# Three expert layers of a vision tower: the order of the first blocks, the place of the first weights, and where the results are fetched and added

## The chip, the cores and the metric

The kernel is one program on one core of a Trainium2 chip. TensorE multiplies matrices, VectorE and ScalarE work on tiles, GpSimd (POOL in the profile) and SyncE (SP) issue most of the transfers between DRAM and SBUF. The metric is the time of one execution in microseconds on the device, as the median of three runs; one more execution was profiled and gave the trace.

## The reference

Four images of 256 tokens with 192 channels pass through a patch embedding and four layers. What matters here are the three feed-forward layers with experts. In moe1 and moe3 each token goes to the two best of eight experts, in the Switch layer to the best of sixteen with a limit of 64 tokens per image and expert:

```python
top_w, top_i = jax.lax.top_k(probs, K)
top_w = top_w / (jnp.sum(top_w, axis=-1, keepdims=True) + 1e-09)
hidden = jax.nn.gelu(jnp.einsum('ecd,edh->ech', padded, w1) + b1[:, None, :], approximate=False)
out = jnp.einsum('ech,ehd->ecd', hidden, w2) + b2[:, None, :]
expert_out = out[se, pos] * pw[:, None]
final = jnp.zeros((T, D), x.dtype).at[pt].add(expert_out)
...
h = h + _L1_ffn_ref(_layernorm(h, axis=-1), ...)
```

Here `padded` holds each expert's tokens and `pw` the weight of a token for its expert. The Switch layer has relu and one expert per token, moe3 silu and a layer norm with a scale and a shift of its own.

## The kernel before

The program is a row of stages; every stage is a block of one instruction list per engine, and all engines meet at its end. The residual `c.H` holds 1024 tokens as 8 tiles of 128 rows and 192 columns. All numbers are fp32.

An expert layer takes three stages. The *route stage* (`route_top2`, `switch_route`) writes the normed rows to DRAM (`write_rows`, tensor `token_rows`), computes the logits, and sorts the pairs of token and expert into at most 23 blocks of 128 rows with one expert each. GpSimd then fetches the rows of blocks 0 and 1 with indirect transfers. The *experts' stage* (`experts_in_blocks`, from line 2045) runs over the blocks. GpSimd first fetches blocks 2 to 7, then, whenever a block is done, scatters its rows to `returned_rows` in DRAM (line 2079) and fetches the block eight ahead. SyncE reads the expert's number and loads its second weights (`w2`, 576 KB, line 2090) into a ring of four buffers. VectorE copies the expert's first weights out of a resident tile `c.wres` (`experts_w` in the profile, line 2189) into a ring of three. TensorE transposes the rows, two blocks at a time (`turn`, lines 2101 to 2103), computes the first product (`hidden`, lines 2117 and 2122) and the second (`outputs`, line 2132). ScalarE copies the transposed rows to SBUF (`take_rows`) and applies the activation. VectorE takes the output from PSUM (lines 2200 and 2204). TensorE's order is written out by hand: turn blocks 0 and 1, turn blocks 2 and 3, then per block the first product, on every second block the turn of the next pair, and the second product of the block before.

The *third stage* (`norm_and_turn` behind moe1 and Switch, `hand_out` behind moe3) waits for the scatters, loads the results of two tiles at a time from `returned_rows` on SyncE (`Returned.load`, line 2022: for each of four pairs of tiles one load per expert of a token), and VectorE adds them to the residual with `scalar_tensor_tensor`, weighted by the gates (line 2223 in moe1 and moe3, line 2427 in Switch). Behind moe1 and Switch a layer norm follows pair by pair, with the square root on ScalarE, and test-time training or attention after it. Behind moe3 two stores of 4 tiles each end the program.

The first weights of moe1 are loaded in its route stage, by SyncE and ScalarE (`load_moe1`, `load_moe1_rest`); those of Switch and moe3 are loaded in stages well ahead of their route. The last work before moe1 is a Nystrom attention; one of its stages (`nystrom_invert`) inverts small matrices by iteration and has no instruction on SyncE.

## Time and profile before

| what | us |
|---|---|
| median of three runs without a profile (1263.51 to 1264.08) | 1263.88 |
| the profiled execution, in all | 1266.35 |
| its span, first to last instruction | 1264.6 |
| route stage of moe1 (540 to 572) | 32.0 |
| experts' stage of moe1 (572 to 696) | 124.0 |
| third stage of moe1 (696 to 716) | 20.0 |
| experts' stage of Switch (834 to 959) | 125.0 |
| third stage of Switch (959 to 973.5) | 14.5 |
| route stage of moe3 (1100 to 1127) | 27.0 |
| experts' stage of moe3 (1127 to 1250.7) | 123.7 |
| last stage (1250.7 to 1264.6) | 13.9 |

The stage limits are read from the timeline to about half a microsecond. In a timeline row the first number is the start from the span's beginning, the second the length of that instruction or run of instructions; the brackets give the idle time ahead of it and what ended that. PEq, SPq and the like are an engine's sequencer: an engine that idled for "PEq L110" waited at the end of a stage. A row of transfers gives the median time from the issue to the landing, that is until the semaphore is raised. "PEclk" is the granted clock of TensorE as a share of 2.4 GHz.

### The profile page before, as it was taken

To read this page: it belongs to the slowest core of one execution; us is meant where nothing else is said; L and a number is where in the kernel's file an instruction comes from. 1 tells how busy PE (TensorE), PEld (TensorE's weight loads), DVE (VectorE), ACT (ScalarE), POOL (GpSimd) and SP (SyncE) were. 2 spreads that over 40 slices of the span, in tenths; PEclk is the share of its full clock that TensorE was granted. 3 is DMA by queue.
4 is the path that set the end of the run, shared out by engine and by line. 5 is a ranking of instruction groups with operands and counts; after the bars stand their busy time and mean duration, and the time that the engine had idled before them with its cause. 6 is when DMAs were issued, how large, how long until landed. Compare 5 with 4: busy or idle time off the path is not lost. (4 is left out here: it accounts for less than half of the span.)

```text
span 1264.6 us, 21987 instructions
## 1 busy us (share of the span) xinstructions
PE 1034.8 (82%) x8683; PEld 814.6 (64%) x8683; DVE 523.3 (41%) x1276; ACT 370.3 (29%) x854; POOL 286.4 (23%) x324
## 2 busy tenths in 40 slices
PE   7788888798998999846998489649994899639993
PEld 7566475554657889736997254539992455529993
DVE  0483774454145367541221561532225154541222
ACT  0434534223333422213433221212221244403320
POOL 1100695311002000223542000034422000133431
PEclk9888988799997799857999599659996989659997
DMA  9500000000000000095752591035542500134552
GB/s 367 160 1 1 0 1 1 3 1 1 1 0 2 3 3 4 2 227 163 237 170 83 118 203 29 25 101 172 162 136 70 112 1 1 49 101 126 173 158 95
DMA packets 44357, 103.17 MB, mean 82 GB/s; under 512 B 6624, under 2 KB 25120, under 8 KB 44128
## 3 DMA queue, kind: packets, MB, share of 16 engines
q1 hardware_dynamic: 31408, 77.59, 21.5%
q0 software_dynamic: 7248, 16.03, 4.8%
q10 hardware_dynamic: 5600, 8.15, 2.3%
q8 instruction: 70, 1.15, 0.4%
q14 instruction: 31, 0.25, 0.1%
HBM read 90.25 MB, written 11.50 MB: 80 GB/s over the span
## 5 line engine op out<-in xcount | busy, mean ns | idle before, releaser
L2132 PE MATMUL psum<-moe_w,moe_hidden 128*128 128x192 f32 x552 | 99.4, 331 | 0.0
L248 PE MATMUL psum<-ident,normed 128*96 128x128 f32 (+1 forms) x168 | 34.9, 337 | 78.1 <-DVE normed L239 64.6
L2132 PEld LDWEIGHTS psum<-moe_w,moe_hidden 128*128 128x128 f32 x552 | 88.6, 190 | 2.9
L248 PEld LDWEIGHTS psum<-ident,normed 128*96 128x96 f32 (+1 forms) x168 | 20.8, 154 | 90.5 <-DVE normed L239 49.4
L2079 POOL DMA_INDIRECT returned_rows<-moe_rows,moe_goes_to x46 | 46.7, 1015 | 133.0 <-DVE moe_rows L2204 69.0
L2117 PE MATMUL psum<-moe_rowsT,moe_w 128*128 128x128 f32 x552 | 71.4, 280 | 0.0
L2117 PEld LDWEIGHTS psum<-moe_rowsT,moe_w 128*128 128x128 f32 x552 | 69.6, 197 | 0.3
L2175 ACT ACTIVATE moe_hidden<-psum,moe_w 128x128 f32<-128x128 f32 x138 | 38.1, 375 | 59.8 <-PE psum L2122 59.8
L1748 POOL DMA_INDIRECT moe_rows<-token_rows,moe_source x46 | 45.7, 993 | 32.4 <-issue 25.0
L2132 PE MATMUL psum<-switch_w,switch_hidden 128*128 128x192 f32 x276 | 49.7, 331 | 0.0
L2189 DVE COPY moe_w<-experts_w 128x1158 f32 (+1 forms) x46 | 35.0, 762 | 27.4 <-issue 16.8
L230 ACT ACTIVATE rstd<-mv,eps 128x2 f32<-128x2 f32 x56 | 16.2, 294 | 102.6 <-DVE mv L224 102.6
L2132 PEld LDWEIGHTS psum<-switch_w,switch_hidden 128*128 128x128 f32 x276 | 44.3, 190 | 1.5
L2122 PE MATMUL psum<-moe_rowsT,moe_w 64*128 64x128 f32 x552 | 43.4, 290 | 0.0
L2204 DVE TENSOR_SCALAR moe_rows<-psum 128x192 f32<-128x192 f32 x23 | 8.2, 357 | 84.7 <-PE psum L2132 84.7
L2204 DVE TENSOR_SCALAR switch_rows<-psum 128x192 f32<-128x192 f32 x23 | 8.2, 358 | 84.4 <-PE psum L2132 84.4
L2170 ACT ACTIVATE switch_hidden<-psum 128x384 f32<-128x384 f32 x46 | 20.1, 488 | 78.2 <-PE psum L2122 78.2
L2200 DVE TENSOR_TENSOR moe_rows<-psum,moe_b 128x192 f32<-128x192 f32 x23 | 8.2, 358 | 83.4 <-PE psum L2132 83.4
L2170 ACT ACTIVATE moe_hidden<-psum 128x384 f32<-128x384 f32 x46 | 20.1, 488 | 72.6 <-PE psum L2122 72.6
L2101 PE MATMUL psum<-ident,moe_rows 128*128 128x128 f32 x46 | 15.0, 326 | 31.9 <-DMA moe_rows<-token_rows,moe_source 17.0
L2079 POOL DMA_INDIRECT returned_rows<-switch_rows,switch_goes_to x23 | 24.5, 1064 | 68.7 <-DVE switch_rows L2204 68.7
L2781 DVE TENSOR_REDUCE att_negmax<-psum 128x4 f32<-128x1024 f32 x24 | 29.2, 1222 | 24.3 <-PE psum L2723 16.3
(487 smaller groups left out, 2346.1 us busy)
## 6 DMA issues: line engine op xcount, KB each, us to landing
moe_w<-moe_w_dram SPq DMA_DIRECT2D x46, 576.0 KB, 3.9
switch_w<-switch_w_dram SPq DMA_DIRECT2D x23, 576.0 KB, 3.9
experts_w<-moe_w_dram SPq DMA_DIRECT2D x2, 2304.0 KB, 15.1
experts_w<-switch_w_dram SPq DMA_DIRECT2D x1, 4608.0 KB, 25.5
experts_w<-switch_w_dram SPq DMA_DIRECT2D x3, 1536.0 KB, 38.3
patches<-patches_dram ACTq DMA_DIRECT2D x8, 512.0 KB, 12.3
patches<-patches_dram SPq DMA_DIRECT2D x8, 512.0 KB, 18.9
moe_outs<-returned_rows SPq DMA_DIRECT2D x16, 192.0 KB, 3.7
```

The costliest lines, as they stand in the source:

```text
L230: self.c.nc.scalar.activation(self.rstd[:, 0, z], self.mv[:, z, 1], ACT.Sqrt, bias=self.eps).then_inc(self.s["norm_std"], 1)
L248: last = pe.transpose(jobs.bank(key)[0:n, i * P:(i + 1) * P], self.XN[:, 2 * q + i, lo:lo + n], self.c.ident[:, :])
L1748: self.c.nc.gpsimd.indirect_dma_start(self.xs[:, b, :], None, self.c.token_rows, at).then_inc(self.c.soft[f"rows_in{b // 2}"], 16)
L2079: nc.gpsimd.indirect_dma_start(c.returns, at, xs[:, b, :], None).then_inc(soft["returned"], 16)
L2117: pe.matmul(banks[half][:, i * P:(i + 1) * P], r1[u][:, m * P:(m + 1) * P], xT[:, b % RINGX, 0, :], start=(i == 0), stop=False, skip_group ...
L2122: last = pe.matmul(banks[half][:, i * P:(i + 1) * P], r1[u][r, FF + i * P:FF + (i + 1) * P], xT[r, b % RINGX, 1, :], start=False, stop=(i ...
L2132: last = pe.matmul(c.bank[2 * u][:, 0:D], hid[b % 2][:, m, :], r2[b % RING2][:, m, :], start=(m == 0), stop=(m == FT - 1))
L2170: last = nc.scalar.activation(hid[b % 2][:, 3 * half:3 * half + 3, :].rearrange("p m n -> p (m n)"), src[:, 0:HALF], func)
L2175: last = nc.scalar.activation(hid[b % 2][:, m, :], src[:, i * P:(i + 1) * P], func, bias=r1[u][:, FF + HALF + m:FF + HALF + m + 1])
L2189: nc.vector.tensor_copy(r1[b % RING][:, 0:width], c.wres[:, 0:E, 0:width][:, e, :]).then_inc(s["w1_copied"], 1)
L2204: nc.vector.tensor_scalar(xs[:, b, :], c.bank[2 * (b % RING)][:, 0:D], 1.0, None, ALU.mult).then_inc(s["outputs_taken"], 1)
L2781: nc.vector.tensor_reduce(dst, two_banks(("s", j)).rearrange("p x (i k) -> p x i k", i=TPB), AX.X, ALU.max, negate=True).then_inc(s["vecto ...
```

## The change

The diff touches the three expert layers and what stands beside them.

- In the experts' stage TensorE computes the first product of block 0 before it turns blocks 2 and 3, and ScalarE's copies follow that order. ScalarE calls the layer's activation once on a spare cell at the start, which loads its table. SyncE issues the second weights of blocks 0 and 1 at once and those of blocks 2 and 3 after the first product.
- The first weights and biases of moe1 are loaded by SyncE in `nystrom_invert`, two stages earlier; the resident tile is allocated there. The second biases stay in the route stage.
- SyncE waits for the scatters and loads the results at the end of the experts' stage, in four loads instead of eight (four of half the size in Switch, as before). In moe1 and moe3 they go into the unused half of the resident tile. For that, the rows of a token's two experts lie side by side in `token_rows` and `returned_rows`.
- ScalarE scales the rows of a token's first expert by its gate; VectorE does the same for the second expert with the addition, as before, and adds ScalarE's rows for two tiles in one instruction. The store at the end of the program goes out in four parts instead of two.

```diff
-    def scalar_part(self, act, jobs):
+    def scalar_part(self, act, jobs, returned=None):
 
         load_table(self.c, ACT.Sqrt)
+        if returned:
+            returned.scale(act, self.s, 0)
         for q in range(3):
+            if returned:
+                returned.scale(act, self.s, q + 1)
             self.deviation(act, q)
...
+        with stage(nc, JOB_SEMS + NORM_SEMS + "scaled ") as (block, s):
...
-                block.sync(returned.load)
...
-                        for t in (2 * q, 2 * q + 1):
-                            returned.add_tile(dve, step, t)
+                        returned.add(dve, step, s, q)
...
-                norm.scalar_part(act, jobs)
+                norm.scalar_part(act, jobs, returned)
...
-        nc.gpsimd.iota(c.pair_ids[:, :], pattern=[[P, 2 * NT]], base=RETURNS, channel_multiplier=1,
+        nc.gpsimd.iota(c.pair_ids[:, :], pattern=[[1, 2], [2 * P, NT]], base=RETURNS, channel_multiplier=2,
...
-        nystrom_invert(c)
+        c.wres = c.ctx.enter_context(c.nc.sbuf_tensor("experts_w1", [P, SE, WROW], F32, side="right"))
+        c.wres_in, c.wres_at = c.ctx.enter_context(c.nc.semaphore("experts_w1_in")), 0
+        nystrom_invert(c, lambda sp: load_experts(c, sp, "moe1", 8, b1=True))
...
+            block.sync(load)
...
-    eng.dma_start(c.token_rows[k * T:(k + 1) * T, :].rearrange("(t p) d -> p t d", p=P), rows[:, :, :]).then_inc(
+    eng.dma_start(c.token_rows.rearrange("(t p k) d -> p t k d", p=P, k=2)[:, :, k, :], rows[:, :, :]).then_inc(
...
-                    load[0](sp)
+                    load(sp)
...
                 write_rows(c, act, 1, c.XN)
-                if load:
-                    load[1](act)
...
-        rows = c.returns[RETURNS:RETURNS + 2 * T, :].rearrange("(k t p) d -> p t k d", p=P, k=2)
+        rows = c.returns[RETURNS:RETURNS + 2 * T, :].rearrange("(t p k) d -> p t k d", p=P, k=2)
         for n in range(4):
-            for k in range(self.K):
-                sp.dma_start(self.outs[:, 2 * n:2 * n + 2, k, :], rows[:, 2 * n:2 * n + 2, k, :]).then_inc(
-                    c.soft[f"back{n}"], 16)
-
-    def add_tile(self, dve, step, t):
-
-        dve.wait_ge(self.c.soft[f"back{t // 2}"], self.c.soft_at[f"back{t // 2}"])
-        self.add(step, t)
+            sp.dma_start(self.outs[:, 2 * n:2 * n + 2, :, :], rows[:, 2 * n:2 * n + 2, 0:K, :]).then_inc(
+                c.soft[f"back{n}"], 16)
+
+    def scale(self, act, s, q):
+
+        act.wait_ge(self.c.soft[f"back{q}"], self.c.soft_at[f"back{q}"])
+        for t in (2 * q, 2 * q + 1):
+            self.c.nc.scalar.activation(self.outs[:, t, 0, :], self.outs[:, t, 0, :], ACT.Identity,
+                                        scale=self.gates[0][:, t:t + 1]).then_inc(s["scaled"], 1)
+
+    def add(self, dve, step, s, q):
+
+        c, nc = self.c, self.c.nc
+        dve.wait_ge(c.soft[f"back{q}"], c.soft_at[f"back{q}"])
+        for gate in self.gates[1:]:
+            for t in (2 * q, 2 * q + 1):
+                mark = nc.vector.scalar_tensor_tensor(c.H[:, t, :], self.outs[:, t, 1, :], gate[:, t:t + 1], c.H[:, t, :],
+                                                      ALU.mult, ALU.add)
+                step.mark(mark) if t % 2 == 0 else step.then(mark)
+        dve.wait_ge(s["scaled"], 2 * q + 2)
+        h = c.H[:, 2 * q:2 * q + 2, :]
+        step.then(nc.vector.tensor_tensor(h, h, self.outs[:, 2 * q:2 * q + 2, 0, :], ALU.add))
...
+                    if 2 <= b < RING2:
+                        sp.wait_ge(s["hidden_ready"], 1)
                     if b >= RING2:
                         sp.wait_ge(s["outputs_ready"], b - RING2 + 1)
                     sp.dma_start(r2[b % RING2][:, :, :], w2[e]).then_inc(s[f"w2_in{b % RING2}"], 16)
+                returned.load(sp)
...
                 turn(0)
-                turn(1)
                 for b in range(BLOCKS):
                     hidden(b)
+                    if b == 0:
+                        turn(1)
...
+                load_table(c, func)
                 if affine is not None:
                     act.wait_ge(c.wres_in, wres_done)
                 take_rows(0)
-                take_rows(1)
...
+                    if b == 0:
+                        take_rows(1)
...
+        outs = c.wres.rearrange("p e w -> p (e w)")[:, 8 * WROW:8 * WROW + 2 * NT * D].rearrange("p (t k d) -> p t k d", t=NT, k=2)
+        returned = Returned(c, outs, gate)
...
-        outs = mem.enter_context(nc.sbuf_tensor(name + "_outs", [P, NT, 2, D], F32))
-
-        def add(step, t):
-            for k in range(2):
-                step.then(nc.vector.scalar_tensor_tensor(c.H[:, t, :], outs[:, t, k, :], gate[k][:, t:t + 1], c.H[:, t, :],
-                                                         ALU.mult, ALU.add))
-
-        then(Returned(c, outs, 2, add))
+            experts_in_blocks(c, name, route, 2, 8, func, b1, affine, load_next=load_next, b2=b2, returned=returned)
+        then(returned)
...
-        def add(step, t):
-
-            step.then(nc.vector.scalar_tensor_tensor(c.H[:, t, :], outs[:, t, 0, :], keep[:, t:t + 1], c.H[:, t, :],
-                                                     ALU.mult, ALU.add))
-
-        experts_in_blocks(c, "switch", route, 1, SE, ACT.Relu, meanwhile=meanwhile)
-        then(Returned(c, outs, 1, add))
+        returned = Returned(c, outs, [keep])
+        experts_in_blocks(c, "switch", route, 1, SE, ACT.Relu, meanwhile=meanwhile, returned=returned)
+        then(returned)
...
     def load_moe1(sp):
-        sp.dma_start(W[0:HF, 0:8, 0:FF], by_expert(w1[:, :, 0, :])).then_inc(c.wres_in, 16)
         sp.dma_start(moe1_b2.rearrange("p e d -> p (e d)"), c.w["moe1_b2"].rearrange("(o e) d -> o (e d)", o=1).broadcast_to([P, 8 * D])).then_inc(c.wres_in, 16)
-
-    def load_moe1_rest(act):
-        act.dma_start(W[HF:P, 0:8, 0:FF], by_expert(w1[:, 0:P - HF, 1, :])).then_inc(c.wres_in, 16)
-        for half in range(2):
-            act.dma_start(W[64 * half:64 * half + 64, 0:8, FF:FF + FF // 2],
-                          by_expert(w1[:, P - HF:HF, 1, half * FF // 2:(half + 1) * FF // 2])).then_inc(c.wres_in, 16)
-        act.dma_start(W[:, 0:8, FF + FF // 2:WROW], by_expert(c.w["moe1_b1"])).then_inc(c.wres_in, 16)
...
+        @block.scalar
+        def _(act):
+            for q in range(4):
+                returned.scale(act, s, q)
+
         @block.vector
         def _(dve):
             step = Steps(dve, s["vector_step"])
-            for g in range(2):
-                for t in range(4 * g, 4 * g + 4):
-                    returned.add_tile(dve, step, t)
+            for q in range(4):
+                returned.add(dve, step, s, q)
                 dve.engine_nop().then_inc(s["added"], 1)
 
         @block.sync
         def _(sp):
-            returned.load(sp)
             rows = out.rearrange("b (t p) d -> p (b t) d", p=P)
-            for g in range(2):
-                sp.wait_ge(s["added"], g + 1)
-                sp.dma_start(rows[:, 4 * g:4 * g + 4, :], c.H[:, 4 * g:4 * g + 4, :]).then_inc(out_done, 16)
-            sp.wait_ge(out_done, 32)
+            for q in range(4):
+                sp.wait_ge(s["added"], q + 1)
+                sp.dma_start(rows[:, 2 * q:2 * q + 2, :], c.H[:, 2 * q:2 * q + 2, :]).then_inc(out_done, 16)
+            sp.wait_ge(out_done, 64)
```

TensorE at the head of moe1's experts' stage, before; `rows_in1` is the arrival of blocks 2 and 3, `moe1_w1_0` holds the first weights of block 0, and the other semaphores are those of the copies:

```order
L2101 MATMUL psum<-ident,moe1_rows 128x128 [waits rows_in1]
L2102 MATMUL psum<-ident,moe1_rows 128x128
L2103 MATMUL psum<-ident,moe1_rows 64x128
L2117 MATMUL psum<-moe1_rowsT,moe1_w1_0 128x128 [waits product_ready_I-1261,vector_took_I-1262]
L2117 MATMUL psum<-moe1_rowsT,moe1_w1_0 128x128 x5
L2122 MATMUL psum<-moe1_rowsT,moe1_w1_0 128x128 x6
```

and of the change:

```order
L2136 MATMUL psum<-moe1_rowsT,moe1_w1_0 128x128 [waits product_ready_I-1263,vector_took_I-1264]
L2136 MATMUL psum<-moe1_rowsT,moe1_w1_0 128x128 x5
L2141 MATMUL psum<-moe1_rowsT,moe1_w1_0 128x128 x6
L2120 MATMUL psum<-ident,moe1_rows 128x128 [waits rows_in1]
L2121 MATMUL psum<-ident,moe1_rows 128x128
L2122 MATMUL psum<-ident,moe1_rows 64x128
```

The product of block 0 has moved ahead of the transposes that wait for `rows_in1`; the other two layers read the same.

SyncE at the end of moe1's experts' stage, before; line 110 ends a stage, `returned` counts the scatters:

```order
L2090 DMA moe1_w2_2<-moe1_w2_dram 128x1152
L110 UNCONDITIONAL_BRANCH
L301 UNCONDITIONAL_BRANCH [waits barrier_Pool_Activation_PE_DVE_SP_release]
L2022 DMA moe1_outs<-returned_rows 128x2x192 [waits returned]
L2022 DMA moe1_outs<-returned_rows 128x2x192 x7
```

and of the change:

```order
L2108 DMA moe1_w2_2<-moe1_w2_dram 128x1152
L2023 DMA experts_w1<-returned_rows 128x2x384 [waits returned]
L2023 DMA experts_w1<-returned_rows 128x2x384 x3
L110 UNCONDITIONAL_BRANCH
L2282 UNCONDITIONAL_BRANCH [waits barrier_Pool_Activation_PE_DVE_SP_release]
```

The loads have moved from behind the meeting of the engines to ahead of it.

VectorE at the start of the stage behind moe1's experts, before, for the first pair of tiles:

```order
L303 UNCONDITIONAL_BRANCH
L2223 SCALAR_TENSOR_TENSOR residual<-moe_outs,moe_gate,residual 128x192 x4
L221 BN_STATS stats<-residual 128x6
L222 BN_STATS stats<-residual 128x6
L224 BN_AGGR mv<-stats 128x2 x2
```

and of the change:

```order
L305 UNCONDITIONAL_BRANCH
L2039 SCALAR_TENSOR_TENSOR residual<-experts_w,moe_gate,residual 128x192 x2
L2044 TENSOR_TENSOR residual<-residual,experts_w 128x384
L221 BN_STATS stats<-residual 128x6
L222 BN_STATS stats<-residual 128x6
L224 BN_AGGR mv<-stats 128x2 x2
```

Of four weighted additions per pair two are left, and one plain addition of both tiles follows them.

## Rows read from the trace of the kernel before

**Rows 1.** Stage table, moe3's experts: stretch, length, busy us per engine, PEclk, DMA, GB/s.
```profile
1127.00:1250.70 123.70, 109.95 (x896) 103.46 (x894) 25.64 (x46) 32.57 (x71) 43.49 (x44) 0.94 0.47 146
```

**Rows 2.** Timeline, TensorE, head of moe3's experts: start, length, line, operation, [idle before].
```profile
1126.55 0.45 PE L2101 MATMUL psum<-ident,moe_rows 128*128 128x128 f32 x1 [5.07 <-PEq L110]
...
1136.32 0.47 PE L2101 MATMUL psum<-ident,moe_rows 128*128 128x128 f32 x1 [8.26 <-DMA moe_rows<-token_rows,moe_source]
...
1137.66 2.77 PE L2117 MATMUL psum<-moe_rowsT,moe_w 128*128 128x128 f32 x12
...
1141.45 1.60 PE L2117 MATMUL psum<-moe_rowsT,moe_w 128*128 128x128 f32 x12
...
1143.85 0.33 PE L2101 MATMUL psum<-ident,moe_rows 128*128 128x128 f32 x1
```

**Rows 3.** Timeline, TensorE, head of moe1's experts.
```profile
571.09 0.45 PE L2101 MATMUL psum<-ident,moe_rows 128*128 128x128 f32 x1 [9.78 <-PEq L110]
...
585.87 1.60 PE L2117 MATMUL psum<-moe_rowsT,moe_w 128*128 128x128 f32 x12
```

**Rows 4.** Timeline, ScalarE and GpSimd in moe3; last row GpSimd in moe1.
```profile
1128.17 1.02 ACT L2156 ACTIVATE moe_rowsT<-psum,moe_affine 128x256 f32<-128x256 f32 x2 [15.66 <-PE psum L2103]
...
1129.94 0.95 POOL L1748 DMA_INDIRECT moe_rows<-token_rows,moe_source  x1 [0.30 <-issue]
...
563.50 0.95 POOL L1748 DMA_INDIRECT moe_rows<-token_rows,moe_source  x1 [0.30 <-issue]
```

**Rows 5.** Issues to landing: fetches of 1123.52 and 1129.94 (moe3), 563.50 (moe1).
```profile
moe_rows<-token_rows,moe_source POOLq DMA_INDIRECT x1, 2.6
...
moe_rows<-token_rows,moe_source POOLq DMA_INDIRECT x1, 6.3
...
moe_rows<-token_rows,moe_source POOLq DMA_INDIRECT x1, 7.2
```

**Rows 6.** Timeline, GpSimd: last scatter of moe1 and of moe3.
```profile
690.42 0.97 POOL L2079 DMA_INDIRECT returned_rows<-moe_rows,moe_goes_to  x1 [0.98 <-DVE moe_rows L2200]
...
1245.88 0.97 POOL L2079 DMA_INDIRECT returned_rows<-moe_rows,moe_goes_to  x1 [0.98 <-DVE moe_rows L2204]
```

**Rows 7.** Issues to landing: the scatters of 690.42 and of 1245.88, alike.
```profile
returned_rows<-moe_rows,moe_goes_to POOLq DMA_INDIRECT x1, 2.3
```

**Rows 8.** Timeline, SyncE: loads of the results in moe1 and moe3.
```profile
695.86 5.46 SPq L2022 DMA_DIRECT2D moe_outs<-returned_rows  x8
...
1250.74 3.97 SPq L2022 DMA_DIRECT2D moe_outs<-returned_rows  x8
```

**Rows 9.** Timeline, VectorE: first additions of moe1, Switch, moe3; the last of moe3.
```profile
700.35 1.78 DVE L2223 SCALAR_TENSOR_TENSOR residual<-moe_outs,moe_gate,residual 128x192 f32<-128x192 f32 x4 [10.21 <-DMA moe_outs<-returned_rows]
...
961.56 0.87 DVE L2427 SCALAR_TENSOR_TENSOR residual<-sw_outs,sw_keep,residual 128x192 f32<-128x192 f32 x2 [4.50 <-DMA sw_outs<-returned_rows]
...
1254.04 1.78 DVE L2223 SCALAR_TENSOR_TENSOR residual<-moe_outs,moe_gate,residual 128x192 f32<-128x192 f32 x4 [8.43 <-DMA moe_outs<-returned_rows]
...
1256.13 5.42 DVE L2223 SCALAR_TENSOR_TENSOR residual<-moe_outs,moe_gate,residual 128x192 f32<-128x192 f32 x12 [0.31 <-DMA moe_outs<-returned_rows]
```

**Rows 10.** Timeline, ScalarE: table load behind moe1's and behind Switch's experts.
```profile
695.87 1.28 ACT L192 ACT_TABLE_LOAD   x1 [8.63 <-PEq L110]
...
697.17 0.20 ACT L192 ACTIVATE spare<-spare_in 128x1 f32<-128x1 f32 x1
...
959.05 1.28 ACT L192 ACT_TABLE_LOAD   x1 [9.98 <-PEq L110]
```

**Rows 11.** Tile view, first and last product of the inverse; timeline, SyncE's Switch loads.
```profile
L1597 PE MATMUL psum<-inv_rest,nys_power_and_invT x1152: 216/218/267, 451.5 to 514.2; 64*64 64x64 f32 x192
...
719.13 22.79 SPq L2039 DMA_DIRECT2D experts_w<-switch_w_dram  x2
```

**Rows 12.** Line view: ns of one (least, median, most), first and last start.
```profile
L735 DVE TENSOR_TENSOR residual<-residual,psum x12: 521/548/555, 302.7 to 535.9; 128x384 f32<-128x384 f32 x12
...
L2851 ACT ACTIVATE normed<-residual,first_scaled_mean,rstd x8: 531/539/547, 1087.0 to 1094.3; 128x192 f32<-128x192 f32 x8
```

More of the change, by code:

```diff
@@ L296, in norm_and_turn @@
     with ExitStack() as mem:
-        with stage(nc, JOB_SEMS + NORM_SEMS) as (block, s):
+        with stage(nc, JOB_SEMS + NORM_SEMS + "scaled ") as (block, s):
             jobs = Jobs(c, s, Norm.turns(width))
             norm = Norm(c, mem, s, X, XN, XT, width, eps, gain, shift)
-            if returned:
-                block.sync(returned.load)
             @block.vector
@@ L1542, in _, with nystrom_invert @@
                                         ALU.mult).then_inc(s["vector_took"], 1)
-def nystrom_invert(c):
+def nystrom_invert(c, load):
     nc = c.nc
@@ L2042, in load_experts, with experts_in_blocks @@
         sp.dma_start(W[:, 0:E, FF + FF // 2:WROW], by_expert(c.w[name + "_b1"])).then_inc(c.wres_in, 16)
-def experts_in_blocks(c, name, route, K, E, func, b1=False, affine=None, meanwhile=None, load_next=(), b2=None):
+def experts_in_blocks(c, name, route, K, E, func, b1=False, affine=None, meanwhile=None, load_next=(), b2=None, returned=None):
     nc = c.nc
@@ L2065, in experts_in_blocks @@
         for n in range(4):
-            c.soft_at[f"back{n}"] += 16 * K
+            c.soft_at[f"back{n}"] += 16
         wres_done = c.wres_at
@@ L2936, in later_layers @@
     moe1_b2 = c.sb("moe1_b2", [P, 8, D], ttt_mem)
[L2938 to L2940 removed]
+    c.wres_at += 16
     def load_moe1(sp):
[L2943 removed]
         sp.dma_start(moe1_b2.rearrange("p e d -> p (e d)"), c.w["moe1_b2"].rearrange("(o e) d -> o (e d)", o=1).broadcast_to([P, 8 * D])).then_inc(c.wres_in, 16)
[L2946 to L2951 removed]
     def norm(returned):
         norm_and_turn(c, c.H, c.XN, c.XT, D, c.eps5, returned=returned)
[L2956 removed]
+    top2_ffn(c, "moe1", c.tile["moe1_gate"], ACT.Gelu, 1e-9, norm, True, load_experts_in_route=load_moe1, load_next=TTT_LATE + LATE, b2=moe1_b2)
     test_time_training(c, load_switch)
@@ L2965, in hand_out @@
 def hand_out(c, returned, out, out_done):
-    with stage(c.nc, "vector_step added") as (block, s):
+    with stage(c.nc, "vector_step scaled added") as (block, s):
+        @block.scalar
+        def _(act):
+            for q in range(4):
+                returned.scale(act, s, q)
         @block.vector
```

13 lines of the change are left out of this document (3 added, 10 removed).

## Prediction

> **What bounds the kernel now.** I first read the table of time by stage. In the three experts' stages TensorE is busy almost throughout, 109.95 of 123.70 us in the last of them [rows 1], and the change alters nothing in the rhythm of the blocks. What can be taken out lies at the two edges of each stage, and there I read the timeline, engine by engine, and for each wait the row of the transfer that ends it.
>
> At the head (the third expert layer, moe3) TensorE turns blocks 0 and 1 at 1126.55, then stands 8.26 us for the row fetch of blocks 2 and 3, turns them at 1136.32, and only then begins the first product, at 1137.66; the second begins at 1141.45 [rows 2]. That second product is the mark I use: from it on the order of work is the same before and after. It stands 14.9 us behind the start; in the first expert layer (moe1) 571.09 to 585.87 is 14.8 [rows 3], and the Switch layer runs the same code on the same sizes. The data of the first product is there much earlier: ScalarE has handed over blocks 0 and 1 at 1128.17 + 1.02 = 1129.19 [rows 4]. The wait is for rows that GpSimd asked for at 1129.94 [rows 4] and that land 6.3 us later; a fetch with nothing beside it lands after 2.6 us [rows 5].
>
> At the tail of moe1 GpSimd issues the last scatter at 690.42 and it lands 2.3 us later, at 692.7, but SyncE issues the first load of the results only at 695.86, in the next stage, and VectorE's first addition is at 700.35; in moe3 the scatter of 1245.88 lands at 1248.2, the load is issued at 1250.74 and VectorE begins at 1254.04 [rows 6 to 9]. From there VectorE works almost without a pause, so its start and its work both count.
>
> **The change part by part.** *First product ahead of the second turn.* Counted from TensorE's start, the turn ends at 1.5 and ScalarE hands over at 2.64 (1129.19 less 1126.55) [rows 2, 4]. The first product took 3.79 us with the clock rising during it, the next one 2.40 (1141.45 to 1143.85) at the high level; at the low level throughout it would be twice that, 4.8 [rows 2]. Without a turn right ahead of it more of it runs at the low level: I take 4.2, between 3.8 and 4.8. It ends near 6.9. The rows of block 3 are asked for at 3.39; they land at 6.0 if nothing is in their way and at 9.7 if as late as now [rows 2, 4, 5]. Only two of the four loads of second weights are now issued beside them, the other two wait for the first product; I take 6.6, nearer to the quiet row, because half of what lay beside the 6.3 is gone. The second turn then follows the first product at once and takes 0.7, about half of the 1.34 that it took at the low level (1136.32 to 1137.66) [rows 2]. Second product at 7.6 instead of 14.9: **7.3 us** per layer, 21.9 for three; bounds per layer 2.4 (rows as late as now, below) and 7.9. The turn of blocks 4 and 5 comes 2.4 us later, at 10.0. Block 5 is asked for two fetches (2 x 1.25) behind block 3 [rows 4], at 5.9, and may take 4.1 before anyone waits. Behind SyncE's new wait stand the second weights of blocks 2 and 3, used over 10 us later, so that wait hides; without that cover it would cost a landing of 3 to 4 us once per layer. ScalarE's table load (1.28 [rows 10]) moves to the stage's start and lies beside the first turn (1.5).
>
> *moe1's first weights a stage earlier.* In moe1 the fetch of block 1, issued at 563.50, lands after 7.2 us, at 570.7, while 4.7 MB (8 x 128 x 1152 x 4 bytes) of first weights come in; all engines begin the next stage only then (571.09) [rows 3 to 5]. Without them it lands after 2.6: **4.6 us**. The five loads go to SyncE in the stage of the inverse, whose products run from 451.5 to 514.2; two loads of twice the rows held SyncE 22.79 us, 11.4 each, and five of those would be 57, still under 63 [rows 11]. Nobody waits there, so they cost nothing. The new order of the rows in DRAM changes addresses, not the size of a fetch or of a scatter, and only the first and the last of each layer are waited for; I price it at nothing.
>
> *Results loaded inside the experts' stage.* SyncE now waits for the scatter itself and issues four loads. The other engines still leave the stage when GpSimd does; I leave that release where it is (695.86 in moe1, where ScalarE starts its table load, 695.87 [rows 8, 10]). In moe1 the first load is issued at 692.75; VectorE's first addition came 4.5 us behind the first issue, in moe3 3.3 [rows 8, 9], so the load lands by 696.0 to 697.2. That hides behind ScalarE's table load, which ends at 697.17 [rows 10]. Then ScalarE scales two tiles, at 0.54 each the nearest row [rows 12], to 698.25; VectorE meanwhile does its two products, and the joint addition of 384 columns takes 0.55 [rows 12]: first pair done at 698.8 instead of 700.35 + 1.78 = 702.1 [rows 9], 3.3 saved. Each later pair costs 2 x 0.44 + 0.55 = 1.43 instead of 1.78, 1.0 over three: **4.3 us**; bounds 3.0 (the load 1.3 later) and 4.7 (0.35 a tile on ScalarE). Switch: the table load ends at 960.35, then 1.08 and 0.55, 962.0 instead of 961.56 + 0.87 = 962.4, and 0.3 less in each of three pairs [rows 9, 10, 12]: **1.4**, bounds 0.5 and 1.8. moe3 has no table load there: issue 1248.25, landing 1251.5, scaled 1252.6, added 1253.2 instead of 1255.8; three more pairs of 1.43 end at 1257.5 instead of 1256.13 + 5.42 = 1261.55 [rows 9, 12]: **4.0**. If the loads follow one another as slowly as the second pair did (1256.13, 2.1 behind the first [rows 9]), 2.4; with a shorter last store, 4.6.
>
> By the Trainium skill ("ScalarE: Activation LUTs", section "What ACT_TABLE_LOAD costs") a change of table costs 1.28 us and a flush of 1.38, 2.66 in all; by that the first scaling in moe1 and in the Switch layer would begin 1.36 later each, and the sum below would be 2.7 smaller. The trace does not agree here: the load of 1.28 at 695.87 is followed by the next activation at 697.17 [rows 10].
>
> **Sum.** 21.9 + 4.6 + 4.3 + 1.4 + 4.0 = 36.2 us. The profiled execution took 1266.35 with a span of 1264.6; the median without a profile is 1263.88. The terms are stretches inside the program, so I take them off the median: **1227.7 us**.
>
> **The rivals.** *The rows come as late as now.* Their lateness may be due to the first two weight loads alone, which are still issued at once. Then the second turn stays at 1136.32, takes 1.34, and the second product follows at 1137.66, but with 1.4 of its own at the low level, 3.79 less 2.40: it saves 2.4 per layer [rows 2]. 7.2 + 4.6 + 9.7 = 21.5, so 1242.4. For it: the fetch is issued after those two loads and starts behind what is queued. Against it: 6.3 against 2.6 for the same fetch [rows 5]; less traffic should land earlier. The Trainium skill ("DMA: Bandwidth & Descriptors", section "Queues, rings and completion order") has each DMA engine take turns between the queues that have work; by that a fetch has its turn whatever stands further back in SyncE's queue, holding back two loads changes nothing, and this rival holds. I give it 0.12.
>
> *GpSimd leaves later.* Its release comes 3.1 us behind the landed scatter in moe1 (692.7 to 695.86) [rows 6 to 8], and the loads now run in that time. If they hold it back as much as the weights held the fetch (7.2 less 2.6, 4.6 us [rows 5]), the tails end 4.6 later each, 13.8 against the 9.7 saved: 1241.5. Against it: the scatter has landed by then. 0.07.
>
> *The first product does not come early,* because something other than the turn holds it, the copies of the first weights say. Then the 21.9 are lost: 1249.6. The hand-over at 1129.19 [rows 4] speaks against it. 0.03.
>
> *Slower.* TensorE's clock: the first product now stands between two waits. If the clock then stays at 1.2 GHz, a block costs up to 109.95 / 23 = 4.8 more [rows 1], and from the eighth such block of the 69 on (36.2 / 4.8 = 7.5) the change loses; with ten per layer, 1227.7 + 144 = 1371.7. Against it: today the clock is at the high level by the second product, 1141.45, after a wait of 8.26 with only one turn ahead of it [rows 2]. 0.02.
>
> **How the numbers follow.** The forecast, with its own bounds from 1222 to 1234, has 0.74; the rivals 0.12, 0.07, 0.03 and 0.02; 0.02 are left for what I do not see. A part of the first two rivals (one layer of three, or half the delay) lies between 1234 and 1240, so 1222 to 1240 holds a little over eight in ten. A measurement of this kernel can tell about 0.2% (2.5 us) from no change. All cases but the slow one and the unseen ones are faster by more: faster 0.96, within 0.2% 0.01, slower 0.03.
>
> **What would show it.** Right: the second product of each layer 7 to 8 us behind its first transpose; the first transpose of moe1 3 us behind the last fetch; the first load of the results issued 2.3 to 3 us behind the last scatter, and ScalarE released where it is now; VectorE's pairs at 1.4 to 1.5 us. Wrong: fetches of block 3 that still take 6 us; a ScalarE that starts its table load more than 5.5 us behind the last scatter of moe1; a wait of TensorE ahead of the turn of blocks 4 and 5; a low granted clock behind the second product.

## The result and the profile after

The changed kernel takes 1244.86 us (median of 4 runs, 1240.77 to 1248.43) beside 1263.98 (4 runs, 1263.51 to 1266.61): a ratio of 0.985, 95% interval 0.982 to 0.988. It is faster by 19 us, about half of the 36 that were forecast, and outside the range of 1222 to 1240. The profiled execution took 1248.43 with a span of 1246.7, 17.9 less than the 1264.6 of before. Taken apart by the same marks in both traces, those 17.9 are:

| stretch (marks) | forecast | traces |
|---|---|---|
| three heads (first transpose to first output product) | -21.9 | -14.6 |
| moe1's route (rows written by SyncE to first transpose) | -4.6 | -4.6 |
| the inverse, with the weights now loaded beside it (all ahead of the rows' write) | 0 | +10.4 |
| three tails (last scatter to SyncE's first load of the next layer, or to the end) | -9.7 | -10.7 |
| the rest, nearly all in the test-time-training stages | 0 | +1.6 |
| sum | -36.2 | -17.9 |

**The inverse.** The timeline of TensorE in the changed kernel, beside the inverse (start, length, line, operation, count, [idle before and its releaser]):

```profile
455.44 1.26 PE L1601 MATMUL psum<-inv_rest,nys_power_and_invT 64*64 64x64 f32 x35 [0.26 <-DVE inv_rest L1627]
459.65 2.02 PE L1601 MATMUL psum<-inv_rest,nys_power_and_invT 64*64 64x64 f32 x61 [2.95 <-issue]
...
469.24 3.68 PE L1597 MATMUL psum<-nys_power_and_invT,inv_rest 64*64 64x128 f32 x32 [4.07 <-issue]
```

The same place before:

```profile
455.56 3.01 PE L1597 MATMUL psum<-inv_rest,nys_power_and_invT 64*64 64x64 f32 x96 [0.26 <-DVE inv_rest L1623]
458.41 5.41 PE L1593 MATMUL psum<-nys_power_and_invT,inv_rest 64*64 64x128 f32 x96
```

Before, 96 products of one kind run through. In the changed kernel the run breaks off behind 35, TensorE stands 2.95 us, goes on, and stands 4.07 once more. "Issue" means that nothing the profile knows of is waited for: no semaphore, no DMA of the program. Behind the second pause 32 products take 3.68 us where 96 took 5.41, at a granted clock of 0.56 between 469 and 476. What was late stands in the DMA table of one and the same window, 448 to 473 us (queue: packets, MB, share of 16 engines), first of the changed kernel,

```profile
DMA packets 3034, 4.79 MB, mean 192 GB/s; under 512 B 984, under 2 KB 2007, under 8 KB 3031
...
q1 hardware_dynamic: 3031, 4.74, 94.9%
q8 instruction: 3, 0.05, 1.1%
```

then of the kernel before:

```profile
DMA packets 5, 0.08 MB, mean 3 GB/s; under 512 B 0, under 2 KB 0, under 8 KB 0
...
q8 instruction: 5, 0.08, 1.3%
```

The inverse is some 1700 small products (1152 of one kind), and instructions come in by DMA too, in blocks of 16 KB (0.08 MB in 5 packets). In these 25 us five blocks came before the change; with the weights on the same 16 DMA engines at 95% only three did. Narrower windows of the changed kernel's table tie the two pauses to these blocks: from 445.6 to 456.7 us there is no instruction packet, from 456.7 to 458.1 one, from 458.1 to 466.3 none, from 466.3 to 467.7 one (the two windows with one):

```profile
q8 instruction: 1, 0.02, 5.8%
...
q8 instruction: 1, 0.02, 6.2%
```

TensorE goes on 1.6 us behind the end of each, at 459.65 and at 469.24. In all eight traces with first weights beside the inverse, this one and seven of the runs below, each of its 21 waits of 0.7 us and more on "issue" ends 1.3 to 1.7 us behind the end of such a packet. The rows' write that follows the stage is issued at 550.80 instead of 540.44, 10.4 later (SyncE's timeline of after, then of before):

```profile
550.80 0.39 SPq L1762 DMA_DIRECT2D token_rows<-normed  x1
```

```profile
540.44 0.39 SPq L1758 DMA_DIRECT2D token_rows<-normed  x1
```

**The heads.** TensorE's timeline in moe1 and moe3, answering to [rows 2, 3]:

```profile
576.88 0.44 PE L2120 MATMUL psum<-ident,moe_rows 128*128 128x128 f32 x1 [5.21 <-PEq L110]
...
579.06 2.93 PE L2136 MATMUL psum<-moe_rowsT,moe_w 128*128 128x128 f32 x12 [0.68 <-ACT moe_rowsT L2173]
...
585.36 0.47 PE L2120 MATMUL psum<-ident,moe_rows 128*128 128x128 f32 x1 [1.78 <-DMA moe_rows<-token_rows,moe_source]
...
586.69 2.77 PE L2136 MATMUL psum<-moe_rowsT,moe_w 128*128 128x128 f32 x12
...
591.77 2.12 PE L2151 MATMUL psum<-moe_w,moe_hidden 128*128 128x192 f32 x12
...
1119.62 0.44 PE L2120 MATMUL psum<-ident,moe_rows 128*128 128x128 f32 x1 [5.09 <-PEq L110]
...
1127.44 0.33 PE L2120 MATMUL psum<-ident,moe_rows 128*128 128x128 f32 x1 [0.62 <-DMA moe_rows<-token_rows,moe_source]
...
1128.15 1.50 PE L2136 MATMUL psum<-moe_rowsT,moe_w 128*128 128x128 f32 x12
...
1131.17 2.12 PE L2151 MATMUL psum<-moe_w,moe_hidden 128*128 128x192 f32 x12
```

The first product is early (2.2 us behind the first transpose in moe1 and the Switch layer, 2.7 in moe3, forecast 2.64), but the second turn still waits for the rows of block 3, 1.78 us in moe1 and 0.62 in moe3 (1.16 in the Switch layer), and in moe1 the second product runs at the low clock: its first part takes 2.77, in moe3 1.50. From first transpose to first output product (the *mark* of a head, from here on) it is 14.9 (moe1), 12.9 (Switch) and 11.6 us (moe3), before 17.9, 18.1 and 18.0. The landing of the fetch of block 3 (issue to landing, moe1 and moe3; Switch 4.4), answering to [rows 5]:

```profile
moe_rows<-token_rows,moe_source POOLq DMA_INDIRECT x1, 5.4
...
moe_rows<-token_rows,moe_source POOLq DMA_INDIRECT x1, 4.4
```

**The tails.** The timeline behind the last scatter of moe1 and of moe3 (GpSimd, SyncE, ScalarE, VectorE), answering to [rows 6 to 10]:

```profile
693.19 0.97 POOL L2095 DMA_INDIRECT returned_rows<-moe_rows,moe_goes_to  x1 [0.98 <-DVE moe_rows L2222]
695.51 1.92 SPq L2023 DMA_DIRECT2D experts_w<-returned_rows  x4
698.65 1.28 ACT L192 ACT_TABLE_LOAD   x1 [8.63 <-PEq L110]
...
700.94 0.56 DVE L2044 TENSOR_TENSOR residual<-residual,experts_w 128x384 f32<-128x384 f32 x1 [1.45 <-ACT experts_w L2030]
...
1232.49 0.97 POOL L2095 DMA_INDIRECT returned_rows<-moe_rows,moe_goes_to  x1 [0.98 <-DVE moe_rows L2226]
1234.81 1.92 SPq L2023 DMA_DIRECT2D experts_w<-returned_rows  x4
...
1243.69 0.56 DVE L2044 TENSOR_TENSOR residual<-residual,experts_w 128x384 f32<-128x384 f32 x1
```

The loads are issued 2.3 us behind the last scatter (3.6 in the Switch layer), in moe1 ScalarE is released 5.46 behind it as before, and moe1's first pair is added 8.3 behind it (700.94 + 0.56 less 693.19) where it was 11.7. moe3's last pair is added 11.8 behind the scatter (forecast 11.6). The tails gained 4.7, 1.5 and 4.5 (forecast 4.3, 1.4, 4.0).

### The profile page after: what moved, and what is told of

The parts are those of the page before. It is cut to its first block and busy times, and to the rows that moved or that the text cites. A ratio compares the mean times of both kernels' runs of the same rounds, so it can differ in the third digit from the quotient of the medians.

```text
span 1246.7 us, 21999 instructions
## 1 busy us (share of the span) xinstructions
PE 1046.0 (84%) x8683; PEld 823.1 (66%) x8683; DVE 519.8 (42%) x1264; ACT 379.6 (30%) x881; POOL 286.6 (23%) x324
## 5 line engine op out<-in xcount | busy, mean ns | idle before, releaser
L2211 DVE COPY moe_w<-experts_w 128x1158 f32 (+1 forms) x46 | 35.0, 763 | 23.2 <-issue 17.1
L1601 PE MATMUL psum<-inv_rest,nys_power_and_invT 64*64 64x64 f32 x1152 | 37.6, 222 | 4.0 <-issue 3.0
L2141 PEld LDWEIGHTS psum<-moe_rowsT,moe_w 64*128 64x128 f32 x552 | 36.2, 196 | 5.9 <-issue 0.7
```

The source lines that it names most:

```text
L1601: last = pe.matmul(bank[r, i * LM:(i + 1) * LM], lhsT[r, co, :], rhs[r, co, :], start=True, stop=True, tile_position=at)
L2141: last = pe.matmul(banks[half][:, i * P:(i + 1) * P], r1[u][r, FF + i * P:FF + (i + 1) * P], xT[r, b % RINGX, 1, :], start=False, stop=(i ...
L2211: nc.vector.tensor_copy(r1[b % RING][:, 0:width], c.wres[:, 0:E, 0:width][:, e, :]).then_inc(s["w1_copied"], 1)
```

## The experiments

Theory A: the loss beside the inverse is TensorE waiting for its own instructions while the weights fill the DMA engines. Theory D: the heads fell short because the two second-weight loads that are still in flight delay the fetch of block 3, and because TensorE's clock is still low behind the wait (F). Times are medians of 4 runs (8 for the head's order) beside 1263.9 to 1264.4 for the kernel before. The changed kernel's own four runs lie between 1240.77 and 1248.43, so a median that differs from its 1244.86 by 3 or 4 us shows little by itself; the marks in the traces show more.

**First weights back in the route stage.**

```diff
-        nystrom_invert(c, lambda sp: load_experts(c, sp, "moe1", 8, b1=True))
+        nystrom_invert(c, None)
...
                 write_rows(c, sp, 0, c.XN)
                 if load:
-                    load(sp)
+                    load[0](sp)
...
                 write_rows(c, act, 1, c.XN)
+                if load:
+                    load[1](act)
...
```

(The two lists of loads are those of before.)

> The changed kernel with moe1's first weights loaded in the route stage again, by SyncE and ScalarE, as before the change. Theory A (TensorE's instructions come in late while the weights are loaded beside the inverse: in the changed kernel it stands 2.95 and 4.07 us there with nothing to wait for): the inverse's last VectorE step falls back from 524.3 to 514.5, the route stage gives up the 4.2 it had gained; 1244.9 - 9.8 + 4.2 = 1239. Rival B (the buffer of the first weights now lies elsewhere, or the stage is longer for another reason than the loads): the stage still ends at 524, and the time is 1244.9 + 4.2 = 1249.

1236.88 us, 0.979 (0.977 to 0.982): 8.0 faster than the changed kernel. The rows' write is issued at 540.66, as before the change, the route takes 30.8 again (571.44 less 540.66; 26.1 in the changed kernel), and TensorE has no wait on "issue" in the stage. Five instruction packets come between 448 and 473:

```profile
q8 instruction: 5, 0.08, 1.4%
```

So theory A's account, not B's: the other place of the buffer costs nothing. This part of the change, forecast as a gain of 4.6, is a loss: 8.0 by the medians, 5.4 by the stretches (without it the inverse is 10.1 shorter and the route 4.7 longer). The heads, which this edit does not touch, have their marks at 12.1, 11.8 and 11.6 in this trace, 3.8 earlier than in the changed kernel's.

**The same loads beside the next stage, which applies the inverse.**

```diff
-        nystrom_invert(c, lambda sp: load_experts(c, sp, "moe1", 8, b1=True))
-        nystrom_apply(c)
+        nystrom_invert(c, None)
+        nystrom_apply(c, lambda sp: load_experts(c, sp, "moe1", 8, b1=True))
...
         with stage(nc, JOB_SEMS + NORM_SEMS + "z_zero v_added") as (block, s):
+            block.sync(load)
```

> The changed kernel with the same five loads one stage later, beside the stage that applies the inverse (16 us, larger and fewer TensorE instructions), not beside the inverse. Theory A: the inverse ends at 514.5 again, the stage after it is at most 1 to 2 us longer, the route keeps its 4.2: 1244.9 - 9.8 + 1 = 1236 (1234 to 1238). Rival C (any stage pays for 4.7 MB beside it, whatever it runs): 8 to 10 us of wait move into this stage, 1243 to 1246.

1234.71 us, 0.976 (0.973 to 0.979), 10.2 faster than the changed kernel. The rows' write is at 539.69 and moe1's first transpose at 565.80, 26.1 behind it: the stages cost nothing and the route keeps its gain. Of the window 514 to 540 us, the DMA table and TensorE's waits, which are the same as without the loads:

```profile
q1 hardware_dynamic: 1953, 4.50, 86.1%
q8 instruction: 2, 0.03, 0.6%
```

```profile
PE psum L248 <- DVE normed L239: 3.2, 3, 1.5
PE psum L1697 <- DVE nys_Z L1724: 1.2, 1, 1.2
```

The same 4.7 MB, at 200 GB/s (517.4 to 540 us) where it was 192 beside the inverse, make TensorE wait for nothing beside larger and fewer products (194 in the 22.6 us from 517.4 on; the quiet inverse runs 640 in 25). That excludes rival C; against a conflict of the incoming weights with the small products themselves speak the packets at the ends of the waits.

**One load at a time beside the inverse.**

```diff
-        nystrom_invert(c, lambda sp: load_experts(c, sp, "moe1", 8, b1=True))
+        nystrom_invert(c, lambda sp: load_experts(c, sp, "moe1", 8, b1=True, paced=True))
...
+    if paced:
+        sp.wait_ge(c.wres_in, 16)
     sp.dma_start(W[HF:P, 0:E, 0:FF], by_expert(w1[:, 0:P - HF, 1, :])).then_inc(c.wres_in, 16)
     for half in range(2):
+        if paced:
+            sp.wait_ge(c.wres_in, 32 + 16 * half)
...
     if b1:
+        if paced:
+            sp.wait_ge(c.wres_in, 64)
```

> The changed kernel with the five loads beside the inverse issued one behind the other, each only when the one before has landed. Theory A1 (a fetch of instructions queues behind everything that is outstanding on its DMA engine): with a fifth outstanding TensorE's two waits of 2.95 and 4.07 shrink below 1 us, the stage ends at 515 to 518, 1235 to 1238. Theory A2 (it takes turns with whatever packets move at the time): while a load runs the engines are as full as before, the waits stay at 2.5 to 4 us each, and the time is 1242 to 1246.

1241.49 us, 0.982 (0.980 to 0.984): neither A1's time nor A2's. One long wait of 4.72 remains and one of 0.78, both in the first load of 2304 KB; beside the smaller ones that follow, 462 to 483 us, TensorE does not wait, and four instruction packets come in 21 us:

```profile
DMA packets 1632, 2.43 MB, mean 116 GB/s; under 512 B 348, under 2 KB 1372, under 8 KB 1628
...
q8 instruction: 4, 0.07, 1.5%
experts_w<-moe_w_dram SPq DMA_DIRECT2D x3, 768.0 KB, 6.5
```

I took from this that only nearly full DMA engines delay the instructions, and tried that:

**Seven loads of at most 768 KB, one at a time.**

```diff
+    if paced:
+        for i in range(3):
+            sp.dma_start(W[32 * i:32 * i + 32, 0:E, 0:FF], by_expert(w1[:, 32 * i:32 * i + 32, 0, :])).then_inc(c.wres_in, 16)
+            sp.wait_ge(c.wres_in, 16 * i + 16)
...
```

(The other four loads wait for each other as in the run before.)

> The changed kernel with the first weights beside the inverse in seven loads of at most 0.79 MB, each issued when the one before has landed (the large one of 2.36 MB in three). In the run with five loads one at a time TensorE waited 4.72 us during the large one, at a DMA share of 0.76 to 0.82 and more, and not at all during the two of 0.79 MB, at 0.57 to 0.60. Theory A3 (the fetches of instructions come late only while the DMA engines are nearly full): no wait over 0.5 us, the inverse ends at 514.5 to 515.5, 1235 to 1237. Rival C (4.7 MB beside the inverse cost some us however they come): a wait of 2 to 5 us somewhere in the first 45 us, 1240 to 1243.

1243.96 us, 0.984 (0.982 to 0.985). Theory A3 as it was put, no wait over 0.5 us, falls: TensorE has four waits, 7.5 us together (its waits between 448 and 514 us: total, times, longest):

```profile
PE psum L1601 <- issue: 5.9, 3, 2.9
PE psum L1597 <- issue: 1.6, 1, 1.6
```

The waits are shorter and more. The DMA share was 0.57 to 0.72 over stretches of 7 us, but that is the mean of a load and the pause behind it. In 40 slices of 448 to 473 us the engines are at nine tenths and more while a load moves:

```profile
DMA  5999720067999950029799993007969996200029
```

So this run does not tell whether engines that are less than full at the moment would let the instructions through. What it shows is one instruction packet per load: six loads of 768 KB, each 6.0 to 6.7 us long, and one packet in each, begun 0.8 to 1.6 us ahead of the load's landing. The quiet inverse takes a packet every 5 us. In the runs with the loads as in the changed kernel VectorE's last step of the inverse ends anywhere between 521.6 and 525.1 (six traces), and at 522.1 and 522.2 in these two: spreading the loads out brought nothing that stands out of that.

**The head's order of before.**

```diff
                 turn(0)
+                turn(1)
                 for b in range(BLOCKS):
                     hidden(b)
-                    if b == 0:
-                        turn(1)
```

(ScalarE's `take_rows` alike, and no load held back: two parts of the change undone at once.)

> The changed kernel with the head's order of before: second turn right behind the first on TensorE and ScalarE, and no second weights held back. The marks of the heads (first product of a block's outputs, counted from the first turn) go back from 14.9, 12.9 and 11.6 to 18.0 each, 14.6 in all: 1244.9 + 14.6 = 1259.5. If the head's order brought nothing of its own and other parts made the gain, 1245.

1260.21 us, 0.997 (0.996 to 0.999): the new head with its two held loads is worth 15.3 (15.0 by the marks, which are 18.2, 18.4 and 17.8), and TensorE stands 8.0 to 8.7 us for the rows again.

**No second weights held back.**

```diff
-                    if 2 <= b < RING2:
-                        sp.wait_ge(s["hidden_ready"], 1)
```

> The changed kernel without the wait that holds back the second weights of blocks 2 and 3 in each expert layer. Theory D (the row fetch shares the DMA engines with what is in flight, so less weight traffic lands it earlier): block 3's rows land 6 us or more behind their issue instead of 4.4 to 5.5, the second turn is 1 to 1.5 later per layer, 1248 to 1250. Rival E (the queues take turns, so what stands behind in SyncE's queue does not matter): landing and turn as in the changed kernel, 1245.

1251.86 us, 0.991 (0.989 to 0.994), 7.0 slower than the changed kernel. The fetch of block 3 lands 7.3, 6.5 and 6.3 us behind its issue (the last is moe3's, shown) and TensorE waits for it (moe3):

```profile
moe_rows<-token_rows,moe_source POOLq DMA_INDIRECT x1, 6.3
```

```profile
1127.77 0.47 PE L2118 MATMUL psum<-ident,moe_rows 128*128 128x128 f32 x1 [2.54 <-DMA moe_rows<-token_rows,moe_source]
```

Theory D, by more than it expected: the marks come at 16.0, 15.7 and 16.0, 8.3 later in all, as behind the longer waits the next products also run at the low clock.

**One load left in flight.**

```diff
-                    if 2 <= b < RING2:
+                    if 1 <= b < RING2:
                         sp.wait_ge(s["hidden_ready"], 1)
```

> The changed kernel with the second weights of blocks 1, 2 and 3 held back until the first product, not of 2 and 3 alone. Theory D: one load of 576 KB is left beside the fetch, block 3's rows land 3 to 3.5 us behind their issue, and the second turn follows the first product with no wait (now 1.78, 1.16 and 0.62): about 3.6 less, with TensorE's clock rising earlier up to 6 less: 1239 to 1241. Rival E: the fetch lands as now, 1245.

1238.50 us, 0.981 (0.978 to 0.983), 6.4 faster than the changed kernel. In all three layers the second turn follows the first product with no wait (moe3; the first transpose was at 1109.69):

```profile
1116.82 0.47 PE L2120 MATMUL psum<-ident,moe_rows 128*128 128x128 f32 x1
...
1118.16 1.50 PE L2136 MATMUL psum<-moe_rowsT,moe_w 128*128 128x128 f32 x12
```

The marks are 11.2, 12.1 and 11.5, together 4.6 earlier than in the changed kernel; the 12.1 of the Switch layer holds a wait of 1.12 us that has come up ahead of the turn of blocks 4 and 5. The rest of the 6.4 is not shown: in this trace the inverse ended 3.3 earlier than in the changed kernel's, and the way from the Switch layer's last scatter to moe3's first transpose took 169.3 instead of 172.3 us, and this edit touches neither.

**The wait filled with idle transposes.**

```diff
                     if b == 0:
+                        for _ in range(6):
+                            pe.transpose(c.bank[7][:, 0:P], c.ident[:, :], c.ident[:, :])
                         turn(1)
```

> The changed kernel with six idle transposes (of the identity into the bank that the next turn overwrites) between the first product and the second turn of each expert layer, where TensorE now waits 1.78, 1.16 and 0.62 us. Theory F (the wait ahead of the second turn is what keeps TensorE at 1.2 GHz past it; the marks are 14.9, 12.9 and 11.6 behind the first turn as the wait is longer): with the wait filled the marks of moe1 and the Switch layer come at 11.6 to 12.5, 2.5 to 4 us in all: 1241 to 1242.5. Rival G (the rise of the clock does not hang on that wait): marks as now or 0.5 later, 1245 to 1246.

1238.81 us, 0.980 (0.979 to 0.982). In moe1 the rows land as late as in the changed kernel (8.50 behind the first transpose, there 8.48), but behind the idle transposes the turn runs at the high clock, 0.33 and 0.27 per transpose instead of 0.47 and 0.42:

```profile
580.46 1.54 PE L2160 MATMUL psum<-ident 128*128 128x128 f32 x6
582.32 0.33 PE L2120 MATMUL psum<-ident,moe_rows 128*128 128x128 f32 x1 [0.32 <-DMA moe_rows<-token_rows,moe_source]
```

The marks are 12.2, 11.9 and 12.1: 2.7 and 1.0 earlier in moe1 and the Switch layer, 0.5 later in moe3. Theory F expected that, but this run does not show it: in the run with the first weights back in the route stage the same head, without idle transposes, waits just as long, and its turn runs at the high clock too (TensorE in moe1 there):

```profile
579.81 0.33 PE L2123 MATMUL psum<-ident,moe_rows 128*128 128x128 f32 x1 [1.73 <-DMA moe_rows<-token_rows,moe_source]
```

There the granted clock had risen ahead of the wait (0.50 up to 577.9, 1.00 from 577.9 to 583), and moe1's mark is 12.1. With one load left in flight and no wait at all, moe1's second turn still ran at the low clock (0.47 and 0.42 per transpose). The wait is thus not all that decides when the clock rises. The time, 6.1 less than the changed kernel's, is 3.1 by the marks; the inverse (521.6 in this trace) and the way to moe3's first transpose were each some 3 us shorter here as well, untouched by the edit.

**The results loaded in the stage behind the experts.**

```diff
+            if returned:
+                block.sync(returned.load)
...
                     sp.dma_start(r2[b % RING2][:, :, :], w2[e]).then_inc(s[f"w2_in{b % RING2}"], 16)
-                returned.load(sp)
...
+            returned.load(sp)
```

> The changed kernel with the four loads of the results issued in the stage behind the experts' again; four loads and the addition on two engines stay. If the earlier issue makes the tails' gain: moe1's loads are issued 3.1 us later and the first joint addition comes 2.2 later, the Switch layer's 1.1, moe3's 2.5; 1244.9 + 5.8 = 1250.7. If fewer loads and the second engine make it, 1245 to 1246.

1251.26 us, 0.990 (0.987 to 0.994), 6.4 slower than the changed kernel, 5.8 expected. In moe3 the loads are issued 4.85 behind the last scatter instead of 2.32:

```profile
1234.43 0.97 POOL L2097 DMA_INDIRECT returned_rows<-moe_rows,moe_goes_to  x1 [0.98 <-DVE moe_rows L2227]
1239.28 1.92 SPq L2025 DMA_DIRECT2D experts_w<-returned_rows  x4
```

Most of the tails' gain is the earlier issue: without it the three tails are 3.20, 2.06 and 1.97 us longer, 7.2 of the 10.7 (6.4 by the medians). What is left, 3.5, goes to the four loads, the two engines and the four stores, which no run took apart.

**Both repairs: first weights beside the stage that applies the inverse, one load left in flight.** (The two diffs above.)

> The first weights beside the stage that applies the inverse, and the second weights of blocks 1, 2 and 3 held back until the first product. If the two gains add up (10.2 of 1244.9 to 1234.7, and 6.4 to 1238.5): 1228. The part of the 6.4 that lay in the inverse (its stage ended 3.3 us earlier in that run) can't be had twice: then 1231 to 1232.

1230.29 us, 0.973 (0.971 to 0.976): the fastest of these kernels, 14.6 ahead of the changed one, with a spread of 1.9 us over its four runs. With both missed steps repaired the time lies 2.6 us from the 1227.7 that were forecast for the changed kernel. moe3's fetch of block 3 lands after

```profile
moe_rows<-token_rows,moe_source POOLq DMA_INDIRECT x1, 2.7
```

and moe1's first transpose stands at 565.91, 11 us ahead of the changed kernel.

## Why the prediction was wrong

**moe1's first weights: the step that failed.** The route gained what was forecast (4.6; 26.1 instead of 30.65). "Nobody waits there, so they cost nothing" was wrong by 10.4 us: I asked which engine waits for those loads, and not who else uses the DMA engines. TensorE does, for its instructions, and the inverse with its small products uses them up fast. Of the 10.4, 7.0 are the two waits, most of the rest the low clock behind the second. (The five loads took 25.6 us, 448.5 to 474.1, where up to 57 were allowed for.) Undone, the kernel gains 8.0 by the medians; moved one stage on, 10.2. The Trainium skill ("Runtime: NRT & Kernel Launch", section "Instruction fetch mechanics") has each engine's instructions refilled in 16 KB blocks by its own DMA queue, at a cost that is mostly hidden; the blocks are those of the trace (0.08 MB in 5 packets), and in the quiet inverse of before the cost is hidden, but beside the weights it is not: 7.0 us of waits here.

**Heads: right mechanism, one term too small.** "I take 6.6, nearer to the quiet row" for the landing of block 3's rows: measured 8.48, 7.86 and 7.82 behind the first transpose, in two layers at the middle between 6.0 and 9.7 and in moe1 beyond it. The reason given, that half of what lay beside the fetch is gone, points at that middle, 7.85; for the 6.6 there was no row. So the second turn waited, ran at the low clock in two layers (1.33 instead of the 0.7 I took), and "the order of work is the same" behind the second product held, but not its clock: in moe1 that product and the next turn lost another 2.0. Second products came at 9.8, 9.2 and 8.5 instead of 7.6, 17.1 saved at that mark where 21.9 were forecast, and another 2.5 went behind it. This is 7.3 of the missing 18.3. Neither end was right because the landing goes by how many weight loads are let through ahead of the first product: with none held back 6.0 to 7.3 us behind the issue over the layers (three kernels), with two held back 5.3 to 5.6 in moe1, 4.2 to 5.0 in the Switch layer and 3.1 to 4.4 in moe3 (six kernels), with three held back 4.2, 2.8 and 2.7 (the last kernel above). Why moe1's lands later than moe3's at the same number stays open.

**The rival of late rows** did not hold. The rule beside it, from the Trainium skill ("DMA: Bandwidth & Descriptors", section "Queues, rings and completion order"), that each engine takes turns between queues, does not make the fetch independent of the weights here: in moe3 6.3, 4.4 and 2.7 us, as four, two or one load were let through ahead of the first product, say otherwise, and each load held back was worth time (8.3 us by the marks for the first two in each layer, 4.6 for the third).

**Tails: right.** Release of ScalarE (5.46 behind the scatter), issue (2.3; in the Switch layer 3.6, beyond the 3 given) and first pair (3.4 saved, forecast 3.3) came as worked out in moe1; the sum was 10.7 against 9.7. ScalarE scaled a pair in 0.80 us where 1.08 was taken. The loads did not hold GpSimd back, so that rival fell. The table load took 1.28 and the first scaling followed at 700.05, 0.12 behind its end at 699.93; in the trace of before the next call came 0.02 behind it.

**The slow rival** fell: the granted clock is 0.97 over moe3's experts from the first transpose on. The clock did cost, but in the heads, by the half microseconds and once by 2 us.

**Not settled:** the 1.6 us lost in the stages of test-time training. Over the first 10 us of their products the granted clock is 0.67 where it was 0.76; from moe1's last scatter to Switch's first transpose the traces with the new tails need 138.4 to 140.4 us, so I take it for scatter, but no run was made for it. From Switch's last scatter to moe3's first transpose the same traces need 168.7 to 172.3 (172.3 in the changed kernel's), also without an edit there; differences of 3 us between medians can be that. The inverse loses 7 us in one trace and 10 in the next, and there the clock differs: between 469 and 476 us it is 0.56 and 0.60 in two traces where the inverse ends at 525.0 and 524.4, and 1.00 in the two where it ends at 521.6 and 521.7. Why it falls in some runs and not in others is open, and so is what else than the wait decides when it rises in a head.

## What to carry to other kernels

A transfer that no engine waits for is free only if nothing else waits for the DMA engines, and here TensorE did, for its instructions. Before hiding a load beside a stage, look how many instructions per us its engines run there and how often the instruction queue in the profile moves in it; put bulk loads beside few large products, not beside hundreds of small ones (here 9 products per us against 26). For a small urgent transfer count the large ones in flight when it is issued, hold back all that are not needed yet, and price what follows a wait of TensorE at either clock: behind 1.7 to 1.9 us of wait moe1's turn ran at the low one in five traces and at the high one in one.

## What the runs showed of the hardware

- Instructions come in packets of 16 KB on DMA queues of their own, and are delayed by other traffic: beside the inverse 5 came in 25 us when quiet, 3 in 25 us beside 192 GB/s, and 4 in 21 us beside 116 GB/s, there without a wait. TensorE's 21 waits for them were 0.8 to 4.7 us each, carry the releaser "issue", and ended 1.3 to 1.7 us behind the end of a packet. Loads of 768 KB one at a time, at a DMA share of 0.57 to 0.72 on the mean, were enough in one run; in another TensorE did not wait beside them.
- The landing of an indirect fetch of one block in moe3 took 6.0 to 6.3, 3.1 to 4.4 and 2.7 us with four, two and one load of 576 KB let through ahead of the first product; in moe1 6.5 to 7.3, 5.3 to 5.6 and 4.2.
- Behind a wait of 1.78 us transposes and products of moe1 stayed at the low clock for another 6 us (585.36 to 591) in the changed kernel; with six idle transposes in its place the turn ran at the high one, but so it did behind a wait of 1.73 us in a run where the clock had risen ahead of the wait.
